# Tiles 4 to 11 of the first product in pairs, seven half-size products for eight; row moments, scaled parameters and output bias on other engines

**Profiler page.** One profiled execution on the slowest core, in us unless ns is written; L12 is line 12 of the kernel. 1 busy time (PEld: TensorE's weight loads), 2 busy tenths in 40 slices (PEclk: granted clock), 3 DMA queues, 4 the chain that ended last, 5 costly groups with the idle time before them and its releaser, 6 DMA issues.

```text
span 711.7 us, 9332 instructions
## 1 busy us (share of the span) xinstructions
PE 702.0 (99%) x3083; PEld 577.4 (81%) x3083; DVE 436.8 (61%) x591; ACT 327.7 (46%) x437; POOL 114.4 (16%) x150
## 2 busy tenths in 40 slices
PE   8999999999999999999999999999999999999996
PEld 5888888888888888888888888888888888887884
DVE  4544475556854578455775558754586555868657
ACT  5744453445444454444454444444444434543441
POOL 0220010003200041000410004100041000415002
PEclk9999999999999999999999999999999999999998
DMA  6724325353263433535244352543425343263301
GB/s 210 281 89 150 114 92 206 109 187 104 88 220 119 162 104 114 211 103 167 99 159 165 115 180 74 193 152 125 149 99 211 133 141 125 88 237 104 103 16 59
DMA packets 30592, 98.83 MB, mean 139 GB/s; under 512 B 3570, under 2 KB 5746, under 8 KB 29554
## 3 DMA queue, kind: packets, MB, share of 16 engines
q1 hardware_dynamic: 28050, 90.79, 37.3%
q0 software_dynamic: 2240, 7.34, 2.7%
q10 hardware_dynamic: 288, 0.52, 0.2%
HBM read 90.25 MB, written 8.39 MB: 139 GB/s over the span
## 4 chain that ended last, share of the span: by engine, by line
PE 93%; DVE 2%; ACT 1%; DMA 1%; issue 1%; SPq 1%; POOL 1%; DVEq 0%; POOLq 0%; ACTq 0%
PE h_bank L244 16%; PE h_bank L246 16%; PE h_bank L245 16%; PE row_bank L246 15%; PE row_bank L244 15%; PE row_bank L245 15%; DMA w_raw<-weights_dram 1%; DVE h_low L496 1%; ACT squares L472 0%; DVE result L534 0%; DVE rows L653 0%; POOL var_eps L746 0%; POOL rstd L749 0%; SPq L208 0%; DVEq L511 0%
## 5 line engine op out<-in xcount | busy, mean ns | idle before, releaser
L490 DVE TENSOR_TENSOR w_low<-w_raw,w_high 128x1024 fp32r<-128x1024 f32 x124 | 152.7, 1231 | 154.5 <-ACT w_high L374 154.5
L374 ACT CAST w_high<-w_raw 128x1024 fp32r<-128x1024 f32 x124 | 130.7, 1055 | 156.9 <-PE row_bank L246 156.7
L244 PE MATMUL row_bank<-w_high,h_high 128*128 128x512 f32 x512 | 199.2, 389 | 0.0
L245 PE MATMUL row_bank<-w_low,h_high 128*128 128x512 f32 x512 | 199.2, 389 | 0.0
L246 PE MATMUL row_bank<-w_high,h_low 128*128 128x512 f32 x512 | 199.2, 389 | 0.0
L244 PE MATMUL h_bank<-x_high,w_high 128*128 128x512 f32 x504 | 196.5, 390 | 1.0 <-DVE w_low L626 0.5
L246 PE MATMUL h_bank<-x_high,w_low 128*128 128x512 f32 x504 | 196.1, 389 | 0.0
L245 PE MATMUL h_bank<-x_low,w_high 128*128 128x512 f32 x504 | 196.1, 389 | 0.0
L380 ACT ACTIVATE hidden<-h_bank,bias 128x512 f32<-128x512 f32 x128 | 88.3, 690 | 196.3 <-PE h_bank L246 196.3
L496 DVE TENSOR_TENSOR h_low<-hidden,h_high 128x512 fp32r<-128x512 f32 x128 | 93.1, 727 | 103.4 <-ACT h_high L383 103.4
L244 PEld LDWEIGHTS h_bank<-x_high,w_high 128*128 128x128 f32 x504 | 94.7, 188 | 22.4 <-DVE w_low L490 1.3
(11 more groups left out here) (64 smaller groups left out, 262.3 us busy)
## 6 DMA issues: line engine op xcount, KB each, us to landing
w_raw<-weights_dram SPq DMA_DIRECT2D x124, 512.0 KB, 3.3
x_residual<-x_rows_dram SPq DMA_DIRECT2D x8, 1024.0 KB, 5.8
x_raw<-xT_dram SPq DMA_DIRECT2D x30, 256.0 KB, 5.0
out_dram<-result POOLq DMA_DIRECT2D x28, 256.0 KB, 2.4
param<-params_dram SPq DMA_DIRECT2D x8, 768.0 KB, 7.9
w_raw<-weights_dram SPq DMA_DIRECT2D x7, 256.0 KB, 5.5
out_dram<-result SPq DMA_DIRECT2D x4, 256.0 KB, 2.0
x_raw<-xT_dram ACTq DMA_DIRECT2D x2, 256.0 KB, 3.4
```

The source lines that it names most:

```text
L244: pe.matmul(bank, s_high, m_high, start=first, stop=False)
L245: pe.matmul(bank, s_high, m_low, start=False, stop=False)
L374: act.copy(w_high[:, slot if to is None else to, :], w_raw[:, slot, :]) \
L490: dve.tensor_tensor(w_low[:, to, :], w_raw[:, slot, :], as_f32(w_high[:, to, :]), ALU.subtract).then_inc(w_split, 1)
```

**Timings so far.**

| what | before |
|---|---|
| median of three runs (lowest to highest) | 715.42 us (713.49 to 716.12) |
| the profiled execution's own time, and its span | 713.39 us, 711.7 us |
| TensorE busy | 702.0 us, 99% of the span, 3083 matmuls |
| VectorE busy | 436.8 us, 61% |
| ScalarE busy | 327.7 us, 46% |
| GpSimd busy | 114.4 us, 16% |

**Task.**

```python
h = jax.nn.gelu(jnp.einsum('bsh,bhi->bsi', input_tensor, Wi_b) + bi_b[:, None, :], approximate=False)
o = jnp.einsum('bsi,bih->bsh', h, Wo_b) + bo_b[:, None, :]
r = o + input_tensor
mu = jnp.mean(r, axis=-1, keepdims=True)
var = jnp.mean(jnp.square(r - mu), axis=-1, keepdims=True)
y = (r - mu) * jax.lax.rsqrt(var + LN_EPS)
y = y * g_b[:, None, :] + be_b[:, None, :]
...
out = jnp.stack([x0 * ct + x1 * st, -x0 * st + x1 * ct, x2 * cp + x3 * sp, -x2 * sp + x3 * cp], axis=-1)
```

**Patch.** For two tiles (A1 above A2) each weight block is a 256 x 256 matrix of four 128-column quarters along the 512 rows of x, and x is split in halves of its 512 rows and of its 512 columns. In tiles 4 to 11, four pairs per batch entry, the eight half-size block products of such a pair become seven by sums of weight quarters (`sum_weights`: four sums per pair, on VectorE) and of x quarters (`sum_x`: four per batch entry), each split into high and low as before (`high_s`, `low_s`, `high_t`, `low_t`). One product is 6 matmuls of 256 columns. Partial sums that go to two places are copied by ScalarE (`seeded`, `fifth`, `partial`), and VectorE adds the right halves in the banks (`upper_right`, `lower_right`). The row mean comes from the running total of the row sum, the variance from a squaring pass on ScalarE (`square_rows`); gamma and beta are scaled by ScalarE (`scale_tables`) and turned by VectorE (`make_shift`); the output bias is added to the residual in SBUF by four accumulating DMAs of GpSimd. The batch body of each engine is written out, without an inner loop over groups.

```diff
+        h_low = sb("h_low", [P, RING, S], F32R)
+
+
+        w_sums = sb("w_sums", [P, 4, 2 * P], F32)
+        s_high = sb("s_high", [P, 4, 2 * P], F32R)
+        s_low = sb("s_low", [P, 4, 2 * P], F32R)
+        x_sums = sb("x_sums", [P, 4, 2 * HALF], F32)
+        t_high = sb("t_high", [P, 4, 2 * HALF], F32R)
+        t_low = sb("t_low", [P, 4, 2 * HALF], F32R)
+        fifth = sb("fifth", [P, HALF], F32)
...
+        LOWER, SIDE = 1, 2
+
+        def upper(q):
+
+            return 0 if q % 2 == 0 else 3
+
+        def nth(b, q):
+            return PAIRS * b + q + 1
+
+        def sum_bank(t):
+
+            if not RING <= t < TILES - RING:
+                return t % RING
+            return LOWER if t % 2 else upper((t - RING) // 2)
+
+        def used_part(t):
+
+            return slice(WI // 2 if RING <= t < TILES - RING and t % 2 else 0, TILE_W)
 
...
                 for t in range(TILES - RING):
+                    if t == 1 and not last:
+                        sp.wait_ge(x_split, KC * (b + 1))
+                        sp.wait_ge(x_sums_step, 4 * (b + 1))
+                        for k in range(KC):
+                            sp.dma_start(x_raw[:, k, :], xT[b + 1][:, k, :]).then_inc(x_landed[k], 16)
...
+            def product(bank, weights_of, x_of, onto=True):
+
+                out_half = h_bank[:, bank, 0:HALF]
+                for k in range(KC // 2):
+                    (w_hi, w_lo), (x_hi, x_lo) = weights_of(k), x_of(k)
+                    pe.matmul(out_half, w_hi, x_hi, start=not onto and k == 0, stop=onto, skip_group_check=onto)
+                    pe.matmul(out_half, w_hi, x_lo, start=False, stop=onto, skip_group_check=onto)
+                    mm = pe.matmul(out_half, w_lo, x_hi, start=False, stop=onto or k == KC // 2 - 1,
+                                   skip_group_check=onto)
+                return mm
...
+
+            def six_products(b, q):
+                t, n = RING + 2 * q, nth(b, q)
+                pe.wait_ge(w_split, TILES * b + t + 1)
+
+                pe.wait_ge(hidden_ready, TILES * b + t - 1)
+                product(upper(q), weights_in(b, t, 0), x_part(0, 0), onto=False).then_inc(first_summed, 1)
+                pe.wait_ge(t_split, 2 * (b + 1))
+                pe.wait_ge(s_split, n)
+                product(SIDE, weights_summed(1), x_summed(1), onto=False).then_inc(fifth_summed, 1)
+                pe.wait_ge(seeded, n)
+                product(upper(q), weights_in(b, t, 1), x_part(1, 0)).then_inc(hidden_summed, 1)
+                product(LOWER, weights_summed(2), x_summed(2)).then_inc(sixth_summed, 1)
+                pe.wait_ge(fifth_copied, n)
+                product(SIDE, weights_summed(4), x_part(1, 1)).then_inc(third_summed, 1)
+                pe.wait_ge(partial_copied, n)
+                product(LOWER, weights_summed(3), x_summed(3)).then_inc(seventh_summed, 1)
+
+            def fourth_product(b, q):
+                t = RING + 2 * q + 1
+                pe.wait_ge(w_split, TILES * b + t + 1)
+                pe.wait_ge(lower_right_ready, nth(b, q))
+                product(LOWER, weights_in(b, t, 1), x_summed(4)).then_inc(hidden_summed, 1)
 
...
-                        sum_hidden(b, t, t)
+                        sum_hidden(b, t)
                 for t in range(LAG, RING):
                     if not is_first(b):
-                        sum_hidden(b, t, t)
-                    add_tile(b, t - LAG, t - LAG, first=(t == LAG))
-                with pe.Fori(1, GROUPS - 1) as g:
-                    for j in range(RING):
-                        sum_hidden(b, g * RING + j, j)
-                        add_tile(b, g * RING + (j - LAG), (j - LAG) % RING)
-                for j in range(RING):
-                    t = TILES - RING + j
-                    sum_hidden(b, t, j, split_slot(b, t))
+                        sum_hidden(b, t)
+                    add_tile(b, t - LAG, first=(t == LAG))
+                for q in range(PAIRS):
+                    six_products(b, q)
+                    add_tile(b, LAG + 2 * q)
+                    fourth_product(b, q)
...
+            def activate(b, e, t):
+                _, (high, _) = splits(b, t)
+                slot = t % RING
                 act.wait_ge(hidden_summed, TILES * b + t + 1)
-                act.activation(hidden[:, slot, :], h_bank[:, slot, :], ACT.Gelu,
+                if RING <= t < TILES - RING and t % 2 == 0:
+                    act.wait_ge(upper_right_ready, nth(b, (t - RING) // 2))
+                act.activation(hidden[:, slot, :], h_bank[:, sum_bank(t), :], ACT.Gelu,
                                bias=bias[:, bass.ds(TILES * e + t, 1)]).then_inc(hidden_ready, 1)
                 act.wait_ge(hidden_ready, TILES * b + t + 1)
-                act.copy(h_high[:, slot if to is None else to, :], hidden[:, slot, :]) \
-                    .then_inc(h_high_ready, 1)
-
...
+            def high_s(b, q):
+
+                act.wait_ge(w_sums_step, 4 * nth(b, q))
+                if q > 0:
+                    act.wait_ge(seventh_summed, nth(b, q) - 1)
+                act.copy(s_high[:], w_sums[:]).then_inc(s_high_ready, 1)
+
+            def high_t(b):
+
+                for i in range(0, 4, 2):
+                    act.wait_ge(x_sums_step, 4 * (b + 1) if i else 4 * b + 2)
+                    act.copy(t_high[:, i:i + 2, :], x_sums[:, i:i + 2, :]).then_inc(t_high_ready, 1)
+
+            def square_rows(b, s):
+                act.activation(squares[:], rows[:, s, :], ACT.Square, bias=minus_mean[:, s:s + 1],
+                               accum_out=square_total[:, s:s + 1]).then_inc(squares_totalled, 1)
+
+            def pair(b, e, q, last):
+                t, n = RING + 2 * q, nth(b, q)
+                act.wait_ge(first_summed, n)
+                act.copy(h_bank[:, LOWER, 0:HALF], h_bank[:, upper(q), 0:HALF]).then_inc(seeded, 1)
+                act.wait_ge(fifth_summed, n)
+                act.copy(fifth[:], h_bank[:, SIDE, 0:HALF]).then_inc(fifth_copied, 1)
+                act.wait_ge(sixth_summed, n)
+                act.copy(partial[:], h_bank[:, LOWER, 0:HALF]).then_inc(partial_copied, 1)
+                high_ahead(b, t + 1)
+                activate(b, e, t)
+                if q + 1 < PAIRS:
+                    high_s(b, q + 1)
+                high_ahead(b, t + LAG)
+                activate(b, e, t + 1)
 
             def sines():
 
...
+            def scale_tables(b, factors):
+
+
+                act.wait_ge(param_landed, 16 * (b + 1))
+                if is_first(b):
+                    act.wait_ge(trig_ready, 1)
+                else:
+                    act.wait_ge(scaled, SB * b)
+                    act.wait_ge(tables_ready, b)
+
+                def of_angle(ap, a):
+                    return ap.rearrange("p g (j a two) -> p g j a two", a=2, two=2)[:, :, :, a, :]
+
+                for to, factor in factors:
+                    for a in range(2):
+                        op = act.activation(of_angle(to[:], a), of_angle(param[:], a), ACT.Copy,
+                                            scale=factor[:, bass.ds(2 * b + a, 1)])
+                    op.then_inc(tables_scaled, 1)
+
...
                     elif t < LAG:
-                        high_ahead(b, 0, t)
-                    activate(b, e, t, t)
-                    if t >= LAG:
-                        high_ahead(b, 0, t)
+                        high_ahead(b, t + LAG)
+                    activate(b, e, t)
+                    if former is not None:
+                        if t == 0:
+                            act.wait_ge(mean_ready, b)
...
-                        activate(b, e, g * RING + j, j)
-                        high_ahead(b, g, j)
+                for q in range(PAIRS):
...
-                for j in range(RING - LAG):
-                    activate(b, e, (GROUPS - 1) * RING + j, j)
-                    high_ahead(b, GROUPS - 1, j)
-                activate(b, e, TILES - 2, (TILES - 2) % RING)
+                activate(b, e, t)
+                high_ahead(b, t + 2)
+                high_t(b + 1)
+                activate(b, e, t + 1)
+                high_ahead(b, t + 3)
+                scale_tables(b, (cosines, sines_))
+                activate(b, e, t + 2)
 
                 act.wait_ge(tile_used, EARLY * b + EARLY - 1)
-                high_w(b + 1, 0, 0)
-                activate(b, e, TILES - 1, (TILES - 1) % RING)
+                high_w(b + 1, 0)
+                activate(b, e, t + 3)
                 high_x(b + 1)
...
+            def sum_weights(b, q):
+                t, done = RING + 2 * q, 4 * (nth(b, q) - 1)
+                if q > 0 or not is_first(b):
+                    dve.wait_ge(s_split, nth(b, q) - 1)
+                for ahead in (t, t + 1):
+                    dve.wait_ge(w_landed[ahead % RING], 16 * (GROUPS * b + ahead // RING + 1))
+                a11, a12 = (w_raw[:, t % RING, c:c + WI // 2] for c in (0, WI // 2))
```

(253 more changed lines are left out.)

237 lines of the change are left out of this document (96 added, 141 removed).

**After the run.** The edit cost 2.3% of the run time.

The changed kernel took 730.15 us (median of four runs, 729.30 to 730.49); the kernel before took 714.66 us beside it. The ratio is 1.0229, 95% interval 1.0215 to 1.0243: slower by about 16 us. The profiled execution took 730.49 us, its span is 728.7 us (711.7 us before, so 17.0 us more in these two traces).

What follows compares the result with a forecast made beforehand. The prediction took TensorE, busy all the time in a steady stretch, to bound the kernel. Its terms summed as 715 - 11 (pairs) + 3 (copies) + 8 (later first pairs) + 6 (first entry) = 721 us, range 700 to 738 us.

Steps and rivals of the forecast that it cites:

- The seven products save 0.34 us per pair, 11 us in all: In the pairs, 42 matmuls of 256 columns at 0.121 us replace 24 of 512: 5.08 for 5.42 us, 32 pairs.
- ScalarE's copies cost 3 us: In the pairs, copies of about 0.4 us must return within one 0.73 us product; 0.1 us a pair allowed, 3 us.
- At each later entry's first pair TensorE waits 1.1 us, 8 us over seven: There a 4.3 us chain from tile 3's GELU to the weight sums' low part outlasts TensorE's work: 8 us over seven.
- VectorE's queue in the first entry costs about 6 us: Before the first entry's pairs, VectorE makes x sums (2.9 us), their low parts (2.5 us) and weight sums: about 6 us.
- The end of the kernel stays: At the kernel's end, no change in time was expected, so the sum has no term for it.
- The strongest case for a faster kernel, 699 us: In the pairs, loads hide entirely and 256 columns cost 0.113 us, saving 22 us; waits come to 6 us: 699 us.

**Why the prediction was right in direction and too small.**

The prediction was 721 us, slower by about 6 us; measured were 730 us, slower by about 16 us. The main cause of the outcome is the first batch entry: TensorE stood twice, 7.0 us before its first pair and 4.2 us inside it, and its clock fell in that time. It stood for VectorE, which works in program order, had the sums and their splits to make, and itself stood 5.58 us for a weight tile whose load came behind the next entry's x. With the first entry's tiles 4 to 11 summed singly again and the next x loaded after tile 7 there, and the rest of the change kept, the kernel took 716.57 us, 1.0045 times the time before.

Point by point:

- *The seven products save 0.34 us per pair, 11 us in all.* Nearly: a matmul of 256 columns took 0.1196 us in the stream and one of 512 columns 0.2267 us (384 in an entry's 87.04 us before), so a pair saves 24 x 0.2267 - 42 x 0.1196 = 0.42 us, 13.4 us over 32 pairs. An eighth fewer columns would have been 0.68 us; a 256-column matmul costs 5% more than half of a 512-column one. The Trainium skill's page "TensorE: Matmul & The Clock Gate", section "LDWEIGHTS (loading the stationary operand)", puts a load at its columns over 1.2 in ns, which makes an estimate of 107 ns for 128 columns. The traces agree: a second load began 0.11 us after the first.
- *ScalarE's copies cost 3 us.* They cost nothing that the trace shows: no wait of TensorE is released by one of the three copies, and the matmuls across them keep their 0.12 us.
- *At each later entry's first pair TensorE waits 1.1 us, 8 us over seven.* Right, in mechanism and size: the profile counts 1.11 us at each, 7.8 us over seven. What the sum left out are short losses around that wait. The gap is 1.27 us (two matmuls' starts less the usual 0.12 us). An entry after the first takes 87.27 us for 87.04 us although its four pairs save 4 x 0.42 us, so all new gaps of an entry come to 0.23 + 1.68 = 1.9 us; the 0.6 us beside the gap lie for the most part at the starts of the first pair's last product and of the second pair. Over six entries that is 11.4 us, and 1.6 us in the last: 13.0 us, which eat the whole saving of the pairs there. The chain was named rightly: with the cast of the weight sums moved ahead of the row squaring on ScalarE, the gap fell to 0.57 us and the kernel took 724.94 us.
- *VectorE's queue in the first entry costs about 6 us.* This is the step that failed, by its size: the term measured 15.6 us, as the first entry grew by 13.95 us although its four pairs save 1.7 us. The estimate added up VectorE's work alone. It left out a load and the order of the queue: the change moves the next entry's x, 1 MB, to the front of the entry, ahead of weight tile 5, and in VectorE's order the first pair's sums, which need tile 5, stand ahead of tile 4's low part, which TensorE needs first. VectorE stood 5.58 us for that tile, with tile 4's high part done since 23.2 us. With this x loaded three tiles later the stand was 0.43 us and the kernel took 724.89 us, at a ratio of 1.0165. The Trainium skill's page "TensorE: Matmul & The Clock Gate", section "Architectural detail: the array is 16× 32×32, not 1× 128×128", says that VectorE's queue is strictly first in, first out; the trace agrees, since tile 4's low part waited behind the sums for 6.8 us.
- The first entry took 102.6 us in the changed kernel and 97.1 us with the x later: 5.5 us of the 15.6 us are the load. With the x later, tile 4's low part ahead of the sums and the angles moved behind the second pair, it took 94.3 us and the kernel 722.96 us: 2.8 us are VectorE's order. The 7.3 us left are near the 6 us predicted. By that trace they are VectorE's work, as predicted, for TensorE still waited 4.6 us for the sums, and the clock, which was not in the sum; no run took the two apart. In the changed kernel, at the lower clock from 31.3 to 43.0 us, about 34 matmuls started 0.213 us apart instead of 0.12 us: 34 x 0.094 = 3.2 us.
- *The end of the kernel stays.* The rows do: from the first row sum to the end of the last row 16.3 us in both traces. But the span ends 1.9 us later after the last store than before, also in the run with the first entry without pairs. What ends last is GpSimd's closing DRAIN instruction, 5.8 us for 3.2 us before. The change gives GpSimd 32 accumulating DMAs beside its 28 stores; whether these lengthen it was not tested.

So 13.4 us saved stand against 13.0 us of new waits in seven entries and 15.6 us in the first: 15.2 us in sum, which with 1.9 us more at the end and 0.1 us less at the start make up the 17.0 us between the two traces. It is luck that the other misses nearly cancel: the pairs saved 2.4 us more and the copies cost 3 us less than in the sum, against 5 us more of gaps in the later entries and 1.9 us at the end. The strongest case for a faster kernel, 699 us, had 22 us saved and 6 us of waits; they were 13.4 and 29 us.

**What to carry to other kernels.**

When a change adds work at the start of a pipeline, walk each in-order queue with the loads in it: an operation that waits for a later load holds back everything behind it, also what the critical engine needs first. A prefetch moved forward competes with the loads that are needed soonest. Where an engine runs without idle time, small waits undo small savings: here the four pairs of an entry saved 1.7 us, and 1.9 us of new gaps, 1.3 us of them at the first pair alone, took that back. So the first step of each round deserves its own account.

**What the runs showed of the hardware that was not expected.**

TensorE's granted clock, 1.00 from 16 to 24 us, was 0.85 in the next 8 us, in which a 7.0 us wait lay, and 0.50 from 32 to 40 us, and the matmuls of 256 columns started 0.213 us apart until 43.0 us instead of 0.12 us; in the kernel before, a wait of 0.51 us at 13.5 us left the clock at 1.00. A 256-column matmul with a weight load of its own costs 0.1196 us, only 5% more than half of a 512-column one (0.1134 us): the loads nearly vanish behind the stream, though after a wait a second load began only 0.11 us after the first, so that both are almost equally long. An accumulating DMA of 256 KB into SBUF took 6.9 us from issue to landing, a store of the same size by GpSimd 2.5 us (medians); no wait of TensorE ends on one. GpSimd's closing DRAIN instruction took 5.8 us in all five kernels with these DMAs and 3.2 us in the one without, and set the end of the span in the five.
